# Both bias rows of a graph network block as 128x128 products with a matrix of ones

## The diff under test

The rows of bk (3 x 256) and b3 (with two rows of zeros below it) lie side by side as 3 x 512. Two small DMAs put them into a zeroed 128 x 512 tile, at partitions 0 and 32. GpSimd rounds the tile to float32r and, on partitions 32 to 63, replaces the copy by what the rounding left off. A product of a 128x128 matrix of ones with this tile gives the bias sum in every row. In layer 0 one such matmul of 512 columns serves both graphs of a lane. In layer 3 a matmul of 256 columns for each graph starts the half bank to which `c_out` then adds. The four `c_bias` additions, the buffer x3b and the 128 KB load of b3 are gone.

```diff
-        self.x3b = c.take(G, D)
...
-        row_hi = sb("row_hi", [2, D], F32R)
-        row = sb("row", [2, D], F32R)
-        b3_rows = sb("b3_rows", [P, D])
+        bias_raw = sb("bias_raw", [P, 2 * D])
+        bias_rows = sb("bias_rows", [P, 2 * D], F32R)
...
-        ones_r = sb("ones_r", [2, P], F32R)
+        ones_r = sb("ones_r", [P, P], F32R)
...
-            sp.dma_start(bk_rows[:], bk).then_inc(bk_loaded, 16)
+
+            sp.wait_ge(bias_zeroed, 1)
+            for p0 in (0, DH):
+                sp.dma_start(bias_raw[p0:p0 + 3, :], bk).then_inc(bias_loaded, 16)
...
-            sp.dma_start(b3_rows[:], b3).then_inc(b3_loaded, 16)
...
-                dst = t.half(0, b)
-                pe.matmul(dst, ones_r[:], row[:], start=(b == 0), stop=False, skip_group_check=True)
-                rows_times(dst, t.xa_hi, t.xa_lo, b, W_H, D, False, False)
+                if b == 0:
+                    both = bias_rows[:, 0:D].unsqueeze(1).broadcast_to([P, G, D])
+                    pe.matmul(t.bank(0).rearrange("p (b d) -> p b d", b=G), ones_r[:], both,
+                              start=True, stop=False, skip_group_check=True)
+                rows_times(t.half(0, b), t.xa_hi, t.xa_lo, b, W_H, D, False, False)
...
-                high_rows(t.half(b, 1), t.h2_hi, b, W_S3, True)
+
+                pe.matmul(t.half(b, 0), ones_r[:], bias_rows[:, D:2 * D], start=True, stop=False,
+                          skip_group_check=True)
+                high_rows(t.half(b, 1), t.h2_hi, b, W_S3, False)
...
-                pe.matmul(t.half(b, 0), t.adj[:, b, :], t.s[:, b, :], start=True, stop=True).then_inc(o_mm, 1)
+                pe.matmul(t.half(b, 0), t.adj[:, b, :], t.s[:, b, :], start=False, stop=True,
+                          skip_group_check=True).then_inc(o_mm, 1)
...
-                dve.wait_ge(x3b_ready, t.at(1))
+                dve.wait_ge(x_ready[2], t.at(1))
                 dve.wait_ge(o_mm, t.at(G, b + 1))
-                dve.tensor_tensor(t.yo[:, b, :], t.bank(b)[:, 0:D], t.x3b[:, b, :], ALU.add).then_inc(y_ready[3], 1)
+                dve.tensor_tensor(t.yo[:, b, :], t.bank(b)[:, 0:D], t.x3[:, b, :], ALU.add).then_inc(y_ready[3], 1)
...
-            def c_bias(t):
-
-                pool.wait_ge(x_ready[2], t.at(1))
-                b3_all = b3_rows[:].unsqueeze(1).broadcast_to([P, G, D])
-                pool.tensor_tensor(t.x3b, t.x3, b3_all, ALU.add).then_inc(x3b_ready, 1)
-
...
+            def split_bias():
+
+                pool.wait_ge(bias_loaded, 16 * 2)
+                pool.tensor_copy(bias_rows[:], bias_raw[:]).then_inc(bias_hi_ready, 1)
+
+                pool.wait_ge(bias_hi_ready, 1)
+                low = slice(DH, 2 * DH)
+                pool.tensor_tensor(bias_rows[low, :], bias_raw[low, :], bias_rows[low, :].bitcast(F32),
+                                   ALU.subtract).then_inc(bias_ready, 1)
...
-            c_bias(l0)
-            c_bias(l1)
-            c_bias(l2)
             norm_scale(3, l0, [0])
             norm_scale(3, l0, [1])
-            c_bias(l3)
```

More of the change, by code:

```diff
@@ L156, in quarter, with build @@
         return self.bank(n)[:, b * P:(b + 1) * P]
-def build(nc, x, xT, aT, wraw, wvT, cols, bk, cT, b3, out):
+def build(nc, x, xT, aT, wraw, wvT, cols, bk, cT, out):
     with ExitStack() as ctx:
@@ L190, in build @@
         l0, l1, l2, l3 = lanes
-        bk_rows = l2.scratch.take(3, D)[0:2]
-        row_raw, row_lo, row_hi0, row_lo1 = (l3.scratch.take(D)[0:2] for _ in range(4))
         wv_loaded = sem("wv_loaded")
         vectors_loaded = sem("vectors_loaded")
-        bk_loaded = sem("bk_loaded")
+        bias_zeroed = sem("bias_zeroed")
+        bias_loaded = sem("bias_loaded")
         w0_loaded = [sem(f"w0_chunk{c}_loaded") for c in range(C)]
@@ L202, in build @@
         w_lo_ready = [sem(f"w{n}_lo_ready") for n in range(8)]
-        b3_loaded = sem("b3_loaded")
         c_zeroed = sem("c_zeroed")
@@ L215, in build @@
         z_const_ready = sem("z_const_ready")
-        row_steps = sem("row_steps")
-        row_ready = sem("row_ready")
+        bias_hi_ready = sem("bias_hi_ready")
+        bias_ready = sem("bias_ready")
         x_loaded = [sem(f"x_loaded{n}") for n in range(LANES)]
@@ L272, in build @@
         wcol_mm = sem("wcol_mm")
-        x3b_ready = sem("x3b_ready")
         ax_mm = sem("ax_mm")
@@ L294, in build @@
         sections = list(zip(edges, edges[1:]))
-        CONSTS = 5
+        CONSTS = 4
         WARM = 10
@@ L672, in has_consts, with has_bias_rows @@
                 pe.wait_ge(scaled_ready, 1)
-            def has_row():
-                pe.wait_ge(row_ready, 1)
+            def has_bias_rows():
+                pe.wait_ge(bias_ready, 1)
             def has_c():
@@ L703, in _ @@
             a_rsum(l0)
-            has_row()
+            has_bias_rows()
             a_xw0(l0, 0)
@@ L1469, in start @@
                 pool.memset(neg_half[:], -0.5).then_inc(consts, 1)
+                pool.memset(bias_raw[:], 0.0).then_inc(bias_zeroed, 1)
                 pool.wait_ge(consts, 3)
@@ L1473, in start @@
                                    pattern=[[-1, P]], channel_multiplier=1).then_inc(ident_ready, 1)
-                pool.tensor_copy(ones_r[:], ones[0:2, :]).then_inc(consts, 2)
+                pool.tensor_copy(ones_r[:], ones[:]).then_inc(consts, 1)
                 pool.memset(c_t[:], 0.0).then_inc(c_zeroed, 1)
@@ L1480, in start @@
                                    pattern=[[-1, P]], channel_multiplier=1).then_inc(scaled_ready, 1)
-            def has_b3():
-                pool.wait_ge(b3_loaded, 16)
             start()
-            bias_row()
+            split_bias()
             norm_scale(0, l0)
@@ L1497, in _ @@
             norm_scale(1, l3)
-            has_b3()
             norm_scale(2, l1)
@@ L1544 @@
                                + [np.broadcast_to(np.asarray(L0_gnn_ab).reshape(1, 1), (P, 1))], axis=1),
-        "bk": np.ascontiguousarray(np.broadcast_to(np.asarray(L0_gnn_bk)[None], (2, 3, D))),
+        "bk": np.concatenate([np.asarray(L0_gnn_bk), np.pad(np.asarray(L3_gnn_b3).reshape(1, D), ((0, 2), (0, 0)))],
+                             axis=1),
         "cT": lay(L1_gnn_C, (C, QH, DH, DH), (1, 3, 0, 2)),
-        "b3": np.ascontiguousarray(np.broadcast_to(np.asarray(L3_gnn_b3).reshape(1, D), (P, D))),
     }
```

## The program it belongs to

```python
# layer 0: a graph attention sum over K = 3 hops, each with its own bias row
H = 0
for k in range(3):
    H = H + Xk @ Wk[k] + bk[k]            # bk: 3 x 256
    Xk = transition @ Xk
x = layernorm(x + relu(H))
...
# layer 3: three graph convolutions; W1/b1 and W2/b2 with relu, the last without
support = x @ W3
out = adj @ support + b3                  # b3: 256
x = layernorm(x + out)
```

## The kernel as it stood

| | us |
|---|---|
| time, median of 3 runs | 131.18 (130.84 to 131.38) |
| span of the profiled execution, slowest core (core 4) | 129.7 |
| spans of all cores | 127.5 to 129.7 |
| PE, DVE, ACT, POOL busy, share of that span | 90%, 67%, 47%, 21% |
| PE busy, 20 to 54 us | 34.00 of 34.00 |
| PE busy, 54 to 80 us | 24.84 of 26.00 |
| PE busy, 80 to 102 us | 21.23 of 22.00 |
| PE busy, 102 to 107 us | 3.00 of 5.00 |
| granted clock of TensorE, 107 to 113 us, core 4 | 0.72 |
| the same, core 2 (span 127.5) | 1.00 |
| the 8 bias matmuls of line 483, from 19.3 to 51.3 us | 0.38 each |

### Its profile

One profiled execution on the slowest core, in us unless ns is written; L12 is line 12 of the kernel. 1 busy time (PEld: TensorE's weight loads), 2 busy tenths in 40 slices (PEclk: granted clock), 3 DMA queues, 4 the chain that ended last, 5 costly groups with the idle time before them and its releaser, 6 DMA issues.

```text
span 129.7 us, 2459 instructions; the slowest of 8 cores (127.5 to 129.7 us)
## 1 busy us (share of the span) xinstructions
PE 116.2 (90%) x936; PEld 103.3 (80%) x936; DVE 86.5 (67%) x251; ACT 60.4 (47%) x125; POOL 26.8 (21%) x44
## 2 busy tenths in 40 slices
PE   6659999999999999999989989989999939999920
PEld 6559997989979987888867868968989939999700
DVE  0313744466780873779779997897879694089892
ACT  4325321433154772648675373246264921796400
POOL 5019800000120010020020120210120770035351
PEclk9975799999999999999999999999999995999996
DMA  3699898200000000000000000000000000002114
GB/s 81 154 262 317 212 250 256 106 0 0 8 0 0 0 3 5 0 0 0 5 0 0 5 0 0 0 0 5 3 0 0 0 0 5 0 0 81 40 40 162
DMA packets 5726, 6.48 MB, mean 50 GB/s; under 512 B 978, under 2 KB 4434, under 8 KB 5716
## 3 DMA queue, kind: packets, MB, share of 16 engines
q1 hardware_dynamic: 5716, 6.34, 17.4%
HBM read 5.29 MB, written 1.05 MB: 49 GB/s over the span
## 4 chain that ended last, share of the span: by engine, by line
PE 61%; DVE 22%; DMA 4%; issue 4%; ACT 2%; POOL 2%; SPq 2%; POOLq 0%; DVEq 0%
PE ps L369 11%; PE ps L371 8%; PE ps L370 8%; PE ps L399 6%; DVE space L1122 6%; DMA wv_t<-in_wvT 4%; DVE st L1099 4%; DVE space L1203 4%; PE ps L532 3%; PE ps L490 3%; PE ps L470 3%; POOL rs L1442 2%; PE ps L392 2%; PE ps L483 2%; DVE space L1252 2%
## 5 line engine op out<-in xcount | busy, mean ns | idle before, releaser
L1442 POOL TENSOR_TENSOR rs<-ve,neg_half 128x2 f32<-128x2 f32 (+1 forms) x20 | 13.4, 671 | 92.2 <-DVE ve L1115 92.2
L369 PE MATMUL ps<-w_hi,split 128*128 128x256 f32 (+2 forms) x64 | 22.1, 345 | 1.4 <-ACT w_hi L867 1.4
L370 PE MATMUL ps<-w_lo,split 128*128 128x256 f32 (+2 forms) x64 | 19.5, 305 | 0.0
L371 PE MATMUL ps<-w_hi,split 128*128 128x256 f32 (+2 forms) x64 | 19.5, 305 | 0.0
L1122 DVE TENSOR_SCALAR space<-space,mv,rs 128x256 f32<-128x256 f32 x32 | 14.7, 495 | 4.1 <-POOL rs L1442 4.0
L872 ACT ACTIVATE space<-ps 128x512 f32<-128x512 f32 x20 | 11.8, 596 | 8.6 <-PE ps L542 3.7
L369 PEld LDWEIGHTS ps<-w_hi,split 128*128 128x128 f32 x64 | 12.9, 201 | 3.4 <-ACT w_hi L867 1.6
L370 PEld LDWEIGHTS ps<-w_lo,split 128*128 128x128 f32 x64 | 12.8, 201 | 0.1
L371 PEld LDWEIGHTS ps<-w_hi,split 128*128 128x128 f32 x64 | 12.7, 199 | 0.0
L872 ACT ACTIVATE split<-ps 128x512 fp32r<-128x512 f32 x12 | 7.1, 596 | 11.6 <-PE ps L392 7.0
L1099 DVE BATCH_NORM_STATS2 st<-space 128x6 f32<-128x256 f32 x32 | 12.3, 417 | 0.3
(11 more groups left out here) (101 smaller groups left out, 246.6 us busy)
## 6 DMA issues: line engine op xcount, KB each, us to landing
w_raw<-in_wraw SPq DMA_DIRECT2D x6, 256.0 KB, 7.2
space<-in_x SPq DMA_DIRECT2D x4, 256.0 KB, 6.2
out<-space SPq DMA_DIRECT2D x8, 128.0 KB, 1.8
space<-in_xT SPq DMA_DIRECT2D x3, 256.0 KB, 6.8
space<-in_aT SPq DMA_DIRECT2D x4, 128.0 KB, 6.0
w_raw<-in_wraw SPq DMA_DIRECT2D x1, 384.0 KB, 6.9
space<-in_xT SPq DMA_DIRECT2D x2, 128.0 KB, 3.1
w_raw<-in_wraw SPq DMA_DIRECT2D x2, 128.0 KB, 4.1
```

The costliest lines, as they stand in the source:

```text
L369: pe.matmul(dst, left[1], right[0], start=start, stop=False, skip_group_check=True)
L370: pe.matmul(dst, left[0], right[1], start=False, stop=False, skip_group_check=True)
L371: return pe.matmul(dst, left[0], right[0], start=False, stop=stop, skip_group_check=True)
L1442: pool.tensor_tensor(t.rs[n][:, part], t.ve[n][:, part], neg_half[:, part], ALU.pow)\
```

## Measured

The edit saved 4.9% of the run time.

The changed kernel takes 124.80 us, the median of 4 runs (124.49 to 125.55), beside 131.28 us for the kernel before on the same chip (4 runs). The ratio is 0.951, with a 95% interval of 0.947 to 0.955. Ratios are taken over undisturbed runs alone, so they can differ a little from the quotient of two medians. The slowest core of the profiled execution spans 123.3 us, instead of 129.7 us.

A forecast was written before the change was run, and what follows sets the result against it. The prediction took TensorE to bound both places and summed 2.2 + 2.1 + 1.0 + 0.3 - 0.95 = 4.65 us, of which it kept about 4.4 us: 126.8 us, range 125.0 to 128.8 us.

The forecast's parts named there:

- The 2-row matmul breaks TensorE's stream: Layer 0: three steps around a 2-row bias matmul take 0.74 us, so one costs up to 0.5 us.
- Eight of them cost 3.2 us, and four full ones 1.0 us, a gain of 2.2 us: Layer 0: eight 2-row bias matmuls cost about 3.2 us, four full ones of 512 columns 1.0 us; gain 2.2 us.
- VectorE is slowed beside the additions, and its late x3 leaves TensorE waiting: Layer 3: beside three GpSimd additions the VectorE subtraction takes 1.52 us instead of 0.67 us; TensorE waits 1.81 us for x3.
- The gap is 2.0 us or a little more: Layer 3: TensorE's wait for x3 and the small wait before it go, 2.0 us or a little more; 2.1 us counted.
- The clock drop behind the gap is worth 1.0 us: Layer 3: cores with the drop are about 1.3 us longer; a filled gap should spare most of it, 1.0 us.
- The fourth addition is worth 0.3 us in the tail: Tail: removing the fourth GpSimd addition is worth at most 0.9 us on VectorE; 0.3 us counted.
- the eight new matmuls cost 0.95 us: Layer 3: eight new bias matmuls of 0.12 us each on TensorE cost 0.95 us.
- A quarter of a microsecond is lost in the middle layers: Between 54 and 102 us TensorE sometimes waits for others, so of 4.65 us about 4.4 us were kept.
- The strongest way to the other side: Middle layers absorb layer 0's gain, layer 3's gap returns with its clock drop, new matmuls add 0.95 us: 132.1 us.

## Afterwards

### Why the prediction was right in its main mechanisms and too small in its sizes

The time fell by 6.5 us, to 124.80 us, where 4.4 us were forecast (126.8 us, range 125.0 to 128.8). The main cause is GpSimd's four additions: with them alone put back, their result unused, the kernel took 129.15 us instead of 124.80, and 0.980 of the time before instead of 0.951, which is 3.8 us. The second cause is the 2-row shape of the old bias matmuls: with it alone put back the kernel took 127.89 us, 0.970 of the time before.

- **The 2-row matmul breaks TensorE's stream.** Right. Eight bias matmuls of full height instead of four left the time at 0.950 of before, so the number of bias matmuls isn't what cost. Against that kernel, eight of 2 rows took 2.90 us more up to the third layernorm of the last lane.
- **Eight of them cost 3.2 us, and four full ones 1.0 us, a gain of 2.2 us.** Mis-sized, and the largest single error, 0.7 us. The prediction took 0.3 to 0.4 us for those behind transposes, on the estimate that transposes slow the next step anyway, and its total of 3.2 us holds only at the low end: four at 0.5 us and four at 0.3 to 0.4 us are 3.2 to 3.6 us. The traces show 0.51 us there too, and 0.50 us among full matmuls. The gain was 2.93 us, as the stretch up to the third layernorm of the last lane shows (79.43 us, and 82.36 us with the 2-row matmuls back).
- **VectorE is slowed beside the additions, and its late x3 leaves TensorE waiting.** Right. The subtraction took 1.52 us beside them and 0.69 us without, and the wait of 1.81 us came back with the additions. The Trainium skill, page "SBUF — State Buffer", section "SBUF: two separate sides", says that VectorE and GpSimd share one pair of ports under an exclusive lock, which a VectorE instruction with two SBUF inputs or in a two-port mode needs. The trace agrees in that only VectorE work beside the additions is stretched (1.52 against 0.67 us in the same run); it doesn't show the lock itself.
- **The gap is 2.0 us or a little more (2.1 us counted).** Mis-sized. It was read from the idle time of TensorE, 0.19 + 1.81 us, but a matmul counts as busy to its modelled end, well past the next start. From the last full product ahead of the gap to the first matmul of `c_ax` of the last lane it was 3.02 us before (103.46 to 106.48 us, core 4) and 0.59 us after (99.87 to 100.46 us), which is 2.43 us less. From the third layernorm of the last lane to the first power of the fourth layernorm, the stretch with this gap, cores that kept their clock gained 2.55 us.
- **The clock drop behind the gap is worth 1.0 us.** Right in kind, too small. That stretch took 12.6 us before on the four cores whose granted clock fell behind the gap (0.72 in the mean from 107 to 113 us on core 4, steps of 0.21 us instead of 0.12), and 11.05 us on the four that stayed at 2.4 GHz: 1.55 us. The prediction put some 1.3 us on it and counted 1.0 us. The spans were a poor measure of it, as they hold the varying start too: the medians of the two groups, 129.1 and 128.1 us, are 1.0 us apart. After, no core falls there (1.00 from 100 to 113 us on all eight), and all take 8.50 us, so the whole 1.55 us is spared. With the additions back, six of eight fall.
- **The fourth addition is worth 0.3 us in the tail, and the eight new matmuls cost 0.95 us.** The two together were forecast to cost 0.65 us and cost 0.21 us. They don't add up as terms of one sum. The tail, from the first power of the fourth layernorm to the last two, took 11.64 us before, 11.60 us after, 11.09 us without the new matmuls, and again 11.64 us with the additions back beside the matmuls. So the addition is worth 0.55 us where the matmuls are missing and 0.04 us where they are there: the two delays lie beside each other, one on VectorE and one on TensorE. The net is a gain of 0.04 us in the tail, less 0.25 us for the two new matmuls that lie ahead of the third layernorm of the last lane.
- **A quarter of a microsecond is lost in the middle layers.** It wasn't. Counted from the first bias matmul, with the 2-row matmuls back the first layernorm of the last lane comes 2.94 us later than in the changed kernel and the third 2.93 us later, so the middle layers absorb nothing.
- **The strongest way to the other side** was that the gain of layer 0 is absorbed and the gap in layer 3 returns as another wait. Neither came: in that stretch no two matmuls start more than 0.31 us apart on any core, where it was 2.1 us before.

The measured terms are 2.93 (layer 0) + 2.55 (gap) + 1.55 (clock) + 0.04 (tail) - 0.25 (two new matmuls) = 6.8 us for a core with the drop, and 5.3 us for one without it. The time is that of the slowest core, which was one with the drop in the profiled execution of before; 6.5 us fits. The start of the kernel, up to the first bias matmul, varied from 17.3 to 20.8 us over the cores of all kernels, and no part of the gain can be placed there.

### What to carry to other kernels

A side engine's large elementwise operation can cost more than its own time, though nobody waits for it, by stretching the VectorE work that runs beside it; look at what VectorE does in the same microseconds, and give such work to TensorE where a full-height matmul of 0.12 us can do it. Size a gap of TensorE by the distance between starts and not by its idle time, and add the clock that is lost behind it. Keep a stream of full-height matmuls free of one with 2 rows, and price such a matmul by the steps on both its sides. Two delays on different engines in one stretch cost the longer of the two and not their sum, so take the measure of each with the other in place and with it gone.

### What the runs showed of the hardware

- A matmul of 2 rows and 256 columns costs 0.50 us in a stream of full ones whose step is 0.12 us, and 0.51 us behind transposes. In the stream three steps in a row are longer: 0.21 us ahead of it, 0.31 us behind it, and 0.22 us for the next. The Trainium skill, page "TensorEngine Tiling (Array Packing)", section "Tiling Modes", says that a change of the tiling mode drains TensorE. That the height of the bias matmuls alone makes the stops agrees with it (0.950 of the time before with eight of 128 rows, 0.970 with eight of 2 rows); the traces don't name the mode of a matmul.
- GpSimd additions of 128x512 slow VectorE from 0.69 to 1.52 us for one subtraction and from 0.73 to 2.63 us for two normalisations. One addition slows one normalisation from 0.41 to 1.37 us.
- Behind the same gap of TensorE, the granted clock fell on four cores of eight in the kernel before, and on six with the additions back. What decides it for a core stayed open.
